# LoRA products and first maxima placed inside the projections of the last two chunks

## The edit

The tail goes. All 35 LoRA tiles and all 12 max groups are placed inside or right behind the projections of chunks 2 and 3; each place is (chunk, projection, part). A projection's 12 matmuls are cut at three points for them. Of the second LoRA split, VectorE does 32 partitions that GpSimd did. The last v is kept in part of another buffer and is turned in attention's first step. The loads of the second keys and of the third and fourth pair of q stand between the stores of chunk 3, and a head's q or k is loaded with two DMAs for three.

```diff
...
-        TAIL = 3
-        PLACES = [(2, m) for m in range(3, 6)] + [(3, m) for m in range(6)] + [(CHUNKS, k) for k in range(TAIL)]
+        PLACES = [(2, 3, 1), (2, 4, 1), (2, 5, 1), (3, 0, 1), (3, 1, 0), (3, 1, 1), (3, 2, 1), (3, 3, 0), (3, 3, 1),
+                  (3, 4, 1), (3, 5, 0), (3, 5, 1)]
         BESIDE = {at: r for r, at in enumerate(PLACES, -LEAD)}
+        assert len(PLACES) == LEAD
+        FIRST_TURN = T_STEP - KT
+        FIRST_TURN_AT = (3, 4, 1)
         LORA_TILES = len(lora_tiles)
-        LORA_IN_TAIL = 5
+        LORA_COUNTS = [((2, 4, 2), 2), ((2, 5, 1), 2), ((2, 5, 2), 2), ((3, 0, 0), 2), ((3, 0, 1), 1), ((3, 0, 2), 1)] \
+            + [((3, m, part), n) for m in range(1, 4) for part, n in enumerate((2, 2, 1))] \
+            + [((3, 4, 0), 2), ((3, 4, 2), 2), ((3, 5, 0), 2), ((3, 5, 1), 2), ((3, 5, 2), 2)]
+        LORA_FIRST = {at: sum(n for _, n in LORA_COUNTS[:k]) for k, (at, _) in enumerate(LORA_COUNTS)}
+        LORA_COUNT = dict(LORA_COUNTS)
+        assert sum(LORA_COUNT.values()) == LORA_TILES
+        TURN_BESIDE = LORA_FIRST[3, 4, 2]
+        V_BESIDE = {2: LORA_FIRST[3, 0, 2], 3: LORA_TILES}
...
-            if c == CHUNKS - 1 and m > 0:
-                return range(4 * m - 4 + 2 * part, 4 * m - 2 + 2 * part)
-            if c == CHUNKS and part == 1:
-                return range(20 + LORA_IN_TAIL * m, min(LORA_TILES, 20 + LORA_IN_TAIL * (m + 1)))
-            return range(0)
+            first = LORA_FIRST.get((c, m, part), 0)
+            return range(first, first + LORA_COUNT.get((c, m, part), 0))
...
-        def vt_bank(c):
-            return VT_BANK if c < CHUNKS - 1 else LAST_VT_BANK
+        def v_turned(c):
+            return vt if c < CHUNKS - 1 else z[:, 0, :]
...
-            return bank[4] if r < 0 else bank[score_bank(r + 1, 1)]
+            return bank[lora_bank(TURN_BESIDE)] if r < 0 else bank[score_bank(r + 1, 1)]
...
                 for head in range(2):
-                    for s, part in enumerate(Q_PARTS):
-                        at = HALF * head + HD * s
-                        sp.dma_start(qaug[r % 4][at:at + HD, :].bitcast(F32),
-                                     q_split[part, bass.ds(row + HD * head, HD), :]).then_inc(s_q[r % 4], 16)
+                    at = HALF * head
+                    rows = bass.ds(row + HD * head, HD)
+                    sp.dma_start(qaug[r % 4][at:at + 2 * HD, :].bitcast(F32), q_split[:, rows, :])\
+                      .then_inc(s_q[r % 4], 16)
+                    sp.dma_start(qaug[r % 4][at + 2 * HD:at + 3 * HD, :].bitcast(F32), q_split[0, rows, :])\
+                      .then_inc(s_q[r % 4], 16)
...
                 for head in range(2):
-                    for s, part in enumerate(K_PARTS):
-                        at = HALF * head + HD * s
-                        sp.dma_start(kaug[r % 2][at:at + HD, :].bitcast(F32), k_split[part, bass.ds(row, HD), :])\
-                          .then_inc(s_k[r % 2], 16)
+                    at = HALF * head
+                    rows = bass.ds(row, HD)
+                    sp.dma_start(kaug[r % 2][at:at + HD, :].bitcast(F32), k_split[0, rows, :])\
+                      .then_inc(s_k[r % 2], 16)
+                    sp.dma_start(kaug[r % 2][at + HD:at + 3 * HD, :].bitcast(F32), k_split[:, rows, :])\
+                      .then_inc(s_k[r % 2], 16)
...
                         load_q(0, 1)
+                    if c == CHUNKS - 1 and m == 0:
+                        sp.wait_ge(s_ones1, 1)
+                        load_k(0, 1)
+                    if c == CHUNKS - 1 and m in (1, 2):
+                        load_q(0, m + 1)
                     if m == 4 and c + 3 < CHUNKS:
...
-            sp.wait_ge(s_ones1, 1)
-            load_k(0, 1)
             place_max(0, 0)
-            for r in range(2, 4):
-                load_q(0, r)
             sp.wait_ge(s_qst[0], 16 * 3 * CHUNKS)
             sp.wait_ge(s_qst[1], 16 * 2 * CHUNKS)
+            sp.wait_ge(s_proj, 6 * CHUNKS)
             load_piece(0, 0)
...
             pool.wait_ge(s_la, 4)
-            low_lora(lb, lb_raw, 3, 4)
-            pool.wait_ge(s_la, 5)
...
                         a.wait_ge(s_wlop, 1)
-                        a.wait_ge(s_la, 5)
+                        a.wait_ge(s_la, 4)
+                        a.wait_ge(s_lb3, 1)
                     a.wait_ge(s_lp, n + 1)
...
                 a.activation(kept[:, b, :, CT * h:CT * (h + 1), :],
-                             bank[vt_bank(c)].rearrange("p (t k d) -> p k t d", t=CT, k=KV_HEADS), ACT.Copy)\
+                             bank[VT_BANK].rearrange("p (t k d) -> p k t d", t=CT, k=KV_HEADS), ACT.Copy)\
                     .then_inc(s_vev, 1)
...
                     keep_lora(c, m, 0)
+                    if (c, m, 1) == FIRST_TURN_AT:
+                        keep_turned(0, FIRST_TURN)
+                    keep_lora(c, m, 1)
                     a.wait_ge(s_proj, 6 * c + m + 1)
...
                         std_of(c + 2, s_sd, s_mv)
-                    keep_lora(c, m, 1)
+                    keep_lora(c, m, 2)
                 keep_lora(c, 5, 0)
+                keep_lora(c, 5, 1)
                 a.wait_ge(s_proj, 6 * c + 6)
...
                     a.wait_ge(s_vback, c)
-                a.activation(vt[:, :], bank[PROJ_BANKS[5]], ACT.Copy).then_inc(s_vt, 1)
-                if BESIDE.get((c, 5)) == T_STEP - KT:
-                    keep_turned(0, T_STEP - KT)
-                keep_lora(c, 5, 1)
+                a.activation(v_turned(c)[:, :], bank[PROJ_BANKS[5]], ACT.Copy).then_inc(s_vt, 1)
+                keep_lora(c, 5, 2)
                 if c == 1:
                     a.activation(warm[:, 1:2], eps[:, :], ACT.Exp)
-            keep_v(CHUNKS - 1)
-            for k in range(TAIL):
-                keep_lora(CHUNKS, k, 1)
-
             def exp_tile(i, r, s):
...
                     exp_tile(i, r, s)
+                    if i == 0 and r == 0 and s == 0:
+                        keep_v(CHUNKS - 1)
                 if r % KT == T_STEP and not (isinstance(i, int) and i == TURNS - 1 and r > TURN - KT):
...
-                for q in units if isinstance(units, range) else range(units):
+                for q in range(units):
                     pair, unit = unit_of(r, q) // MAXUNITS, unit_of(r, q) % MAXUNITS
...
+            def beside(c, m, part):
+
+                if (c, m, part) in BESIDE:
+                    max_step(0, BESIDE[c, m, part], 2)
+
             v.memset(kaug[0][:, :].bitcast(F32), 1.0).then_inc(s_ones, 1)
...
                     n = 5 * c + m
+                    beside(c, m, 0)
                     v.wait_ge(s_q1, n + 1)
...
                         .then_inc(s_res, 1)
-                    if (c, m) in BESIDE:
-                        max_step(0, BESIDE[c, m], range(0, 1))
+                    if c == 2 and m == 1:
+                        v.wait_ge(s_la, 3)
+                        v.tensor_tensor(lb[96:P, :], lb_raw[96:P, :], lb[96:P, :], ALU.subtract).then_inc(s_lb3, 1)
                     if m == MEAN_BEHIND and c + 2 < CHUNKS:
...
                         norm(c + 2)
-                    if (c, m) in BESIDE:
-                        max_step(0, BESIDE[c, m], range(1, 2))
-                if (c, 5) in BESIDE:
-                    max_step(0, BESIDE[c, 5], 2)
-            for k in range(TAIL):
-                max_step(0, BESIDE[CHUNKS, k], 2)
+                    beside(c, m, 1)
+                beside(c, 5, 0)
+                beside(c, 5, 1)
...
                 if unit == 0 and half == 0:
-                    pe.wait_ge(s_q[pair % 4], 16 * 6 * (i + pair // 4 + 1))
+                    pe.wait_ge(s_q[pair % 4], 16 * LOADS * (i + pair // 4 + 1))
                     if pair % 2 == 0:
-                        pe.wait_ge(s_k[pair // 2 % 2], 16 * 6 * (i + pair // 4 + 1))
+                        pe.wait_ge(s_k[pair // 2 % 2], 16 * LOADS * (i + pair // 4 + 1))
                 if half == 0 and (not isinstance(i, int) or TURN_UNITS * i + u >= 2):
...
                 else:
-                    pe.wait_ge(s_res, 5 * CHUNKS)
+                    pe.wait_ge(s_lev, TURN_BESIDE - 1)
                 pe.transpose(turn_bank(r)[:, 0:P], negmax[pair % 2][:, :], ident[:, :]).then_inc(s_mturn, 1)
...
                         max_unit(0, r, q, half)
-                if r == T_STEP - KT:
-                    pe.wait_ge(s_ones, 4)
-                    turn_max(0, r)
...
                     if n == 0:
-                        pe.wait_ge(s_la, 5)
-                        pe.wait_ge(s_vev, CHUNKS - 1)
+                        pe.wait_ge(s_la, 4)
+                        pe.wait_ge(s_lb3, 1)
+                    if n == TURN_BESIDE:
+                        pe.wait_ge(s_mrows, 1)
+                    if n == V_BESIDE[2]:
+                        pe.wait_ge(s_vev, 3)
                     if n >= 2:
...
                     pe.wait_ge(s_vev, c)
+                if c >= 2:
+                    pe.wait_ge(s_lev, V_BESIDE[c])
```

(39 more changed lines are left out.)

## The computation

```python
x = x + attn(layernorm(x), w_q, w_k, w_v, w_o)
x = x + ffn(layernorm(x), gate_w, up_w, down_w, gate_a, gate_b, up_a, up_b, down_a, down_b)
# attn: softmax(q k^T / sqrt(16)) v, then @ w_o;  softmax takes off each row's maximum
# ffn:
def _matmul_lora(x, w, a, b, scale=1.0):
    out = jnp.einsum('bsd,hd->bsh', x, w)
    out = out + jnp.einsum('bsr,hr->bsh', jnp.einsum('bsd,rd->bsr', x, a), b) * scale
    return out
hidden = jax.nn.silu(gate) * up
out = _matmul_lora(hidden, down_w, down_a, down_b)
```

## Baseline

| | before |
|---|---|
| median of 3 runs | 1245.91 us |
| profiled execution, its own time | 1241.7 us |
| its span in the trace | 1239.9 us |
| TensorE busy | 1187.6 us (96%) |
| VectorE busy | 774.5 us (62%) |
| ScalarE busy | 687.4 us (55%) |
| mean granted TensorE clock | 0.985 |

### One profiled run, no edit

One profiled execution on the slowest core, in us unless ns is written; L12 is line 12 of the kernel. 1 busy time (PEld: TensorE's weight loads), 2 busy tenths in 40 slices (PEclk: granted clock), 3 DMA queues, 4 the chain that ended last, 5 costly groups with the idle time before them and its releaser, 6 DMA issues.

```text
span 1239.9 us, 16536 instructions
## 1 busy us (share of the span) xinstructions
PE 1187.6 (96%) x6371; PEld 670.4 (54%) x6371; DVE 774.5 (62%) x814; ACT 687.4 (55%) x1307; POOL 202.9 (16%) x220
## 2 busy tenths in 40 slices
PE   6998999999999999999999999889999999999998
PEld 5774333333333333333333333338878887887886
DVE  6665888898888898888988888321133123124112
ACT  3335788888888888888888888352112103112111
POOL 4350021212111121212121211102001100300000
PEclk9997899999999999999999999989999999999999
DMA  7642112121212111211212122113004003101100
GB/s 240 212 161 90 31 53 65 35 73 44 75 32 71 48 54 53 60 60 42 66 48 72 33 62 84 47 44 137 1 35 170 1 34 116 55 1 51 51 1 34
DMA packets 44622, 81.84 MB, mean 66 GB/s; under 512 B 10624, under 2 KB 12672, under 8 KB 43904
## 3 DMA queue, kind: packets, MB, share of 16 engines
q1 hardware_dynamic: 44544, 80.79, 20.1%
HBM read 52.71 MB, written 27.53 MB: 65 GB/s over the span
## 4 chain that ended last, share of the span: by engine, by line
PE 82%; ACT 10%; issue 3%; DVE 2%; DMA 2%; SPq 0%; DVEq 0%; ACTq 0%
PE psum L1236 20%; PE psum L1222 20%; PE psum L1085 13%; PE psum L1087 12%; PE psum L1086 12%; ACT probs L799 9%; PE psum L1115 3%; PE psum L1152 1%; DMA q_parts<-qp 1%; DMA den<-inverted_sums 1%; PE psum L1292 1%; PE psum L1130 1%; DMA w_raw<-w_q 1%; DVE o_in L978 1%; DVE stats L879 0%
## 5 line engine op out<-in xcount | busy, mean ns | idle before, releaser
L915 DVE TENSOR_REDUCE negmax<-psum 128x1 f32<-128x1024 f32 x512 | 601.3, 1220 | 84.7 <-PE psum L1115 84.7
L799 ACT ACTIVATE probs<-psum 128x512 f32<-128x512 f32 x1024 | 532.3, 603 | 128.7 <-PE psum L1222 125.4
L1222 PE MATMUL psum<-qaug,kaug 50*128 50x512 f32 x1024 | 382.4, 452 | 28.0 <-ACT probs L799 14.9
L1115 PE MATMUL psum<-kaug,qaug 48*128 48x512 f32 x1024 | 395.3, 469 | 1.2 <-DVE negmax L915 1.2
L1222 PEld LDWEIGHTS psum<-qaug,kaug 50*128 50x128 f32 x1024 | 171.5, 186 | 318.8 <-ACT probs L799 258.4
L1236 PE MATMUL psum<-probs,v_cur 128*32 128x512 f32 x2048 | 276.7, 613 | 0.0
L1115 PEld LDWEIGHTS psum<-kaug,qaug 48*128 48x128 f32 x1024 | 165.6, 186 | 29.9 <-DVE negmax L915 14.5
L847 ACT ACTIVATE act<-psum 128x512 f32<-128x512 f32 (+1 forms) x44 | 26.3, 598 | 276.3 <-PE psum L1087 276.3
L1024 DVE TENSOR_TENSOR act<-psum,act 128x512 f32<-128x512 f32 (+1 forms) x44 | 30.4, 691 | 237.7 <-ACT act L847 237.7
L1085 PE MATMUL psum<-z2h,w_hi 128*128 128x512 f32 (+1 forms) x352 | 139.0, 395 | 1.7 <-DVE z2l L1051 1.7
L1087 PE MATMUL psum<-z2l,w_hi 128*128 128x512 f32 (+1 forms) x352 | 138.8, 394 | 0.0
(11 more groups left out here) (91 smaller groups left out, 891.3 us busy)
## 6 DMA issues: line engine op xcount, KB each, us to landing
qaug<-q_parts SPq DMA_DIRECT2D x192, 64.0 KB, 2.2
stage<-w_ffn SPq DMA_DIRECT2D x32, 260.0 KB, 2.7
q_parts<-qp SPq DMA_DIRECT2D x16, 512.0 KB, 3.2
o_sums<-o_raw SPq DMA_DIRECT2D x32, 256.0 KB, 2.1
kaug<-k_parts SPq DMA_DIRECT2D x96, 64.0 KB, 2.2
xin<-x SPq DMA_DIRECT2D x16, 256.0 KB, 3.3
o_in<-o_sums SPq DMA_DIRECT2D x16, 256.0 KB
den<-inverted_sums SPq DMA_DIRECT2D x16, 256.0 KB
```

The costliest lines, as they stand in the source:

```text
L799: a.activation(probs[(r % 2) * 4 + s][:, :], bank[score_bank(r, s)], ACT.Exp, scale=SCALE)\
L915: v.tensor_reduce(negmax[pair % 2][:, col:col + 1], maxslot[q], AX_X, ALU.max, negate=True).then_inc(s_mred, 1)
L1115: ins = pe.matmul(maxslot[q][:, half * 512:(half + 1) * 512], qaug[pair % 4][rows, qt * P:(qt + 1) * P], kaug[pair // 2 % 2][rows, half * ...
L1222: pe.matmul(bank[score_bank(r, s)], kaug[pair // 2 % 2][rows, kt * P:(kt + 1) * P], qaug[pair % 4][rows, half * CHUNK:(half + 1) * CHUNK], ...
```

## On the chip

Run time went up by 5.2%.

The changed kernel is slower: 1312.1 us median of 4 runs (1305.94 to 1313.55), against 1246.43 us (1241.02 to 1251.66) for the kernel before. The ratio is 1.0518, with an interval of 1.0461 to 1.0575. Its span in the trace is 1311.6 us for 1239.9 us before, and its mean granted TensorE clock is 0.949 for 0.985.

A forecast was written before the change was run, and what follows sets the result against it. The prediction took TensorE to bound the part through chunk 3, and attention. Removing the tail gave 18.3 - 3.7 - 2.1 - 0.4 + 1 - 2 = 11 us, so 1235 us, range 1229 to 1241.

The forecast's parts named there:

- Attention itself has the same work and is bound by TensorE, so the gain should reach the end.: In attention: unchanged work, bound by TensorE, so the 11 us gained before it should shorten the whole kernel.
- the sum: Whole kernel: the forecast gain, 18.3 - 3.7 - 2.1 - 0.4 + 1 - 2 = 11 us.
- The 18.3 us of the tail behind the last projection leave the path.: From the max group at 101.64 us to attention's first score at 119.93 us: all 18.3 us leave the path.
- the same prices: In chunk 3: 0.25 us a LoRA tile, 3.7 us for 15; 0.71 us a max group, 2.1 us for three.
- Turning the last v costs 0.4 us.: Work given back from the removed tail: turning v costs 0.4 us of the gain.
- TensorE waits. I estimate 2 us for that.: In chunk 3 and at attention's start: TensorE waits where max groups stand close or first maxima follow, 2 us lost.
- the forecast 11 us: Whole kernel: the net gain forecast from removing the tail, 11 us.
- Nine groups in chunk 3 keep VectorE too busy.: In chunk 3: nine max groups, each keeping VectorE 2.35 us, make TensorE wait; part of the 2 us estimate.
- The clock stays high at the turn to attention, worth 1 us.: In attention's first steps: the low clock reached there before; if it stays high, the gain is 1 us.
- The strongest way to the other side: Gaps inside chunk 3 halve the clock into attention, some 22 us; with 6 us more waits about 1252 us; no own chance.

## Afterwards

### Why the prediction was wrong

The main cause of the measured outcome is the shape of the merged loads. A head's q or k came with a DMA whose slowest dimension is the pair of parts, 2, and it ran on 2 of 16 DMA engines: a DMA share of 0.13 for seven microseconds, with TensorE's first use of k 10 us after the last load was issued. TensorE waited 14 times in attention, 32.4 us in all. Behind ten of these waits the granted clock fell to 0.50, and such a wait cost 3.3 to 6.3 us; where it stayed at 1.00 a wait cost 2.0 to 2.4 us, no more than itself. The 13 turns from the first wait to the last make 55 us of the 70 us that the span lost in attention. Ahead of attention a wait of 4.4 us for k was added. Put alone into the kernel before, these loads made it 1321.18 us; with three loads a head put back, the changed kernel took 1244.0 us; with the rows outermost, and as many DMAs of the same sizes, 1244.07 us. The prediction said 1235 us, range 1229 to 1241, and 0.05 for slower by over 1%; measured were 1312.1 us.

The Trainium skill states this in "DMA: Bandwidth & Descriptors", section "Why a DMA increments its semaphore by 16 and not by 1": the transfer is spread over the largest number of engines, at most 16, that divides the slowest dimension of both sides. By that rule a source of 2 parts, for a destination of 32 rows, gives 2 engines, and a source with 16 rows outermost gives 16. The trace agrees with its 0.13, and with the 0.54 that the share reached with the rows outermost.

Step by step:

- *"Attention itself has the same work and is bound by TensorE, so the gain should reach the end."* This is the step that failed, and by far the largest. The work of the compute engines was the same, but the loads that feed it were rewritten, and the sum has no term for them. The trace before gave no warning of a limit in the loads: each landed in 2.2 us. But the diff changed their shape. TensorE of the changed kernel stood ready at 179.11 us, 7.4 us after the last load was issued, and even that was too early for them.
- *The 18.3 us of the tail behind the last projection leave the path.* The tail did go. In the prediction, though, it began at the max group at 101.64 us, which belonged to the last projection. The real tail begins after it. The stretch of 18.3 us held four groups and 17 LoRA tiles, not three and 15, so the work given back at the same prices is 2.8 + 4.2 = 7.0 us and not 5.8. The term was 1.2 us too small.
- *Turning the last v costs 0.4 us.* With the loads put back and VectorE's LoRA share cut it begins at 114.48 us, in attention's first step, and the next matmul at 115.04: 0.56 us, near enough.
- *"TensorE waits. I estimate 2 us for that."* The estimate looked for the waits in chunk 3 and at attention's start. With the loads put back, TensorE's wait stood in chunk 2: 4.59 us, since a 32-row LoRA split was moved to VectorE in front of two evictions of q. The sum has no term for this move either, though the trace before showed GpSimd taking 14.50 us for two such splits. The VectorE instruction took 8.52 us, of which 3.56 us were its own: so much it took where GpSimd's share was cut. With VectorE's share of it cut away the kernel took 1239.44 us, with GpSimd's 1238.92 us, 0.9949 and 0.9926 of before (with the loads put back alone it was 1.0): this is where 6 to 9 us of the forecast 11 us had gone. In the changed kernel the same instruction took 8.49 us beside the wait for k.
- *Nine groups in chunk 3 keep VectorE too busy.* Hardly: the view of TensorE's waits there shows one wait for the reductions, of 0.28 us. The joints cost more (chain of the kernel with the loads put back and VectorE's LoRA share cut). A max group set between two matmuls of one projection took 0.84 to 0.98 us of the chain, and one at a projection's end 0.66 us, and the matmul behind a group took 0.43 us of it for 0.23 us.
- *The clock stays high at the turn to attention, worth 1 us.* It did with the loads put back: 1.00 from 120 to 130 us, for 0.50 before. But the same kernel had a low stretch behind its wait in chunk 2 instead (0.66 from 70 to 80 us), so this gain was given back there. In the changed kernel itself the clock was 0.98 from 120 to 125 us and 0.50 from 125 to 130, so there the gain did not come either.
- *"The strongest way to the other side"* was a fall of the clock behind gaps inside chunk 3, with 1252 us. Clock falls behind gaps are what happened, but in attention, behind ten of 14 waits, and in chunk 2, not in chunk 3, and the gaps came from loads.

The kernel before had this row for the loads of q (the last number is the time to landing, in us) and this one for GpSimd's two splits (start us, busy us):

```profile
qaug<-q_parts SPq DMA_DIRECT2D x192, 64.0 KB, 2.2
```

```profile
62.19 14.50 POOL L603 TENSOR_TENSOR lb<-lb_raw,lb 32x3264 fp32r<-32x3264 f32 x2
```

The two windows that show the point on the clock at the turn to attention are of the kernel with three loads a head:

```profile
70.00:80.00 10.00, 5.91 (x16) 4.10 (x16) 6.87 (x5) 0.45 (x1) 0.00 (x0) 0.66 0.28 105
...
125.00:130.00 5.00, 4.85 (x36) 1.99 (x32) 4.51 (x5) 3.43 (x8) 0.00 (x0) 1.00 0.02 3
```

Of the forecast 11 us, some 2 to 5 us stay missing with either LoRA share cut away. The longer joints and the 1.2 us of the mis-sized term are of that size; this is read from the traces and was not tried by itself.

### What to carry to other kernels

When a diff rewrites a load, look at the slowest dimension of both sides before anything else: here fewer and larger DMAs were worse, since that dimension was 2. A DMA share that stood still at 2/16 while TensorE waited was the mark of it. When an instruction moves from one engine to another, price it on the new one and look at what stands behind it in that engine's order and at what the old engine runs beside it.

### What the runs showed of the hardware

- Loads with 2 outermost, of 128 KB, kept a DMA share of 0.13 at 52 GB/s with two packets in flight, so about 26 GB/s for each of two engines (an estimate from these two numbers). With 16 outermost a load of the same size landed in 2.8 us.
- A wait of TensorE of 2.6 us for a load cost as much again, since the granted clock fell behind it: TensorE resumed at 181.70 us, and the clock was 0.91 from 182 to 183 us, 0.50 from 183 to 189 and 0.68 from 189 to 190. But behind four of the 14 waits of attention, one of them of 2.47 us, the clock stayed at 1.00, and a turn that began with such a wait was longer by no more than the wait. So a short wait has no fixed price.
- VectorE's subtraction of two SBUF tiles did not run while GpSimd's subtraction of two SBUF tiles did: 32 columns took 5.12 us and ended with GpSimd's instruction, 3264 columns took 8.52 us beside it and 3.56 us without it. VectorE's evictions out of PSUM were not held back so (0.69 us with GpSimd's instruction beside them and without). The Trainium skill's "SBUF — State Buffer", section "SBUF: two separate sides", has the two engines share a pair of ports under an exclusive lock, which a VectorE instruction with two SBUF inputs needs when GpSimd's reads SBUF, so that the later one waits for the whole of the other; these three durations agree with it.
